# The span table of a graph network's edge loop: a partition all-reduce on GpSimd instead of transposes and a matmul on TensorE

## The chip, the cores and the metric

One core of a Trainium2 chip runs the program. The metric is the device time of one execution in microseconds (us), and the time given for a kernel is the median over its runs.

The engines have short names: PE is TensorE (PEld its weight loads), DVE is VectorE, ACT is ScalarE, POOL is GpSimd and SP is SyncE. A trailing q (POOLq) is an engine's sequencer, which reads the program ahead of the engine and keeps the waits on semaphores.

## The reference

Four graph layers are run over 1024 nodes of 128 features and 16384 edges. Each has the form "normalise, relu, layer, add to x". The first one is where the change is made:

```python
edge_index = jnp.stack([src, dst])
h = jnp.maximum(_layernorm(x, axis=-1), 0.0)
x = x + _L0_gnn_ref(h, edge_index, ...)
...
row, col = (edge_index[0], edge_index[1])
m = jnp.concatenate([x[row], x[col]], axis=1)
m = jax.nn.relu(m @ Wm1 + bm1)
m = jax.nn.relu(m @ Wm2 + bm2)
m_sum = jax.ops.segment_sum(m, row, num_segments=x.shape[0])
u_sum = _f_match(x)
h = jnp.concatenate([x, m_sum, u_sum], axis=1)
h = jax.nn.relu(h @ Wn1 + bn1)
out = jax.nn.relu(h @ Wn2 + bn2)
```

The second layer is an attention of three convolutions and four heads, `x @ W` with a bias `b` each. The third is a mean over the first ten neighbours, the fourth a weighted sum. These three don't gather edges one by one: they use dense 1024 x 1024 matrices (edge counts, kept edges, edge weights) that the edge loop of the first layer fills on the way.

## The kernel before

**Stages.** From 0 to 117 us the edges are counted and sorted by source block (eight blocks of 128 nodes), 128 steps of one-hot matmuls (L974). The products of `h` with the two halves of `Wm1` are stored to DRAM as two tables, `Ptab` and `Qtab`. From 119 to 510 us the edge loop runs over pairs: a pair is 256 sorted edges, two chunks of 128, and belongs to one source block. There are at most 72 pairs (`NPAIR`) and 144 chunks (`NCH`). From 510 us the rest runs: the node layer, the attention (L1152 to L1238, with POOL multiplying at L349), the mean and the weighted sum.

**The edge loop.** POOL gathers each pair with four indirect DMAs (L306), two from `Ptab` and two from `Qtab`, into one of two slots of `G`. It keeps one pair ahead: `gather(i, s)` (L311 to L321) waits for the pair's indices (`stg_ready`) and for the message of the pair that had the slot before (`msg_ready`), and reports the other slot's landing as `gathered`. DVE writes the next indices (`indices`, L571) and adds the two gathered halves into `MS` (`edge` in the profile; L726, L743 and L735), and signals `msg_ready`. PE transposes `MS` (L1017), ACT applies the relu (`m1_ready`), PE multiplies by `Wm2` (L1024 to L1026), and then adds one-hot products into the banks of the dense matrices (L1069, L1072) and the message sums (L1082). The matmul loop of a pair needs `m1_ready` of its own pair and `msg_ready` of the next one (L1052, L1053).

**The spans.** The dense matrices' columns are destination nodes in eight blocks of 128. The edges of a pair are also sorted by destination, so a pair touches only some of the eight. For each pair PE reads from `rngi` (L1060) one number, 8 x first block + last, and loops over these blocks only. `rngi` is made once, before the loop. DVE writes into `rngp` per edge the block and its mirror, masked where the chunk is not full (L681 to L683). A maximum over the two chunks (`rngm`, L684) leaves 72 columns of each kind. PE transposes both (L1009), so that a pair is a partition. DVE takes the maximum along the row (L698) and works the number out with 13 small operations on 72 x 1 (L700 to L713). PE turns the column `spanc` into a row (L1040), and DVE copies it into one partition of `rngi` (L723).

**What sets the order.** The program of each engine is written by hand and runs in that order. `Chain`/`link` makes DVE wait for each instruction's own completion. POOL's part ahead of the loop is this:

```python
eng.wait_ge(S("stg_ready"), 2)
for t in range(2):
    for k in range(2):
        rows(0, t, k)
g.sem_inc(S("gathered"), 1)
for t in range(2):
    for k in range(2):
        rows(1, t, k)
eng.wait_ge(S("slot0_landed"), 64)
g.sem_inc(S("gathered"), 1)
```

**The biases.** `bm1` (8 times, L951) and the attention's `bg` (8 times in each of three layers, L1201) are added on PE by a matmul of the 128 x 128 tile `first`, whose row 0 is ones and the rest zeros, with the bias broadcast to all partitions. `ones` is a 128 x 128 tile of ones.

Of the kernel before, what the change touches and what calls it, by code (L numbers as in the profile page):

```python
# [20 lines left out]
P = 128  # L21
# [34 lines left out]
def gnn_kernel(nc, I, out):  # L56
    ctx = ExitStack()
    with ctx:
        sems = {}

        def S(name):

            if name not in sems:
                sems[name] = ctx.enter_context(nc.semaphore(name))
            return sems[name]

        def sb(name, shape, dt=fp32):
            return ctx.enter_context(nc.sbuf_tensor(name, shape, dt))
# [79 lines left out]
        rngm = sb("rngm", [P, 2, NPAIR])  # L148
        rngf = sb("rngf", [NPAIR, 2])
        half_i = sb("half_i", [NPAIR, 1], i32)  # L150
        nfrom = sb("nfrom", [NPAIR, 1])
        spanc = sb("spanc", [NPAIR, 1])
        rngi = sb("rngi", [1, NPAIR], i32)
        first = sb("first", [P, P])
# [133 lines left out]
        def _(eng):  # L288
# [38 lines left out]
            g.sem_inc(S("gathered"), 1)  # L327
            for t in range(2):
                for k in range(2):
                    rows(1, t, k)  # L330
# [194 lines left out]
        def _(eng):  # L525
# [53 lines left out]
            link(v.memset(first[:], 0.0))  # L579
            link(v.memset(first[0:1, :], 1.0))  # L580
# [93 lines left out]
            for slot in range(2):  # L674
# [8 lines left out]
            link(v.tensor_tensor(rngp[:, 0, :], sew0[:], valid[:], ALU.mult))  # L683
            v.tensor_reduce(rngm[:], rngp[:].rearrange("p a (g k) -> p a g k", k=2), AX.X, ALU.max)\  # L684
                .then_inc(S("spans_masked"), 1)
# [11 lines left out]
            eng.wait_ge(S("spans_turned"), 1)  # L697
            link(v.tensor_reduce(rngf[:], bank(7)[0:NPAIR, 0:2 * P].rearrange("g (a p) -> g a p", a=2), AX.X, ALU.max))  # L698
            least, most = rngf[:, 0:1], rngf[:, 1:2]
            link(v.tensor_scalar(most, most, 1.0, -1.0, ALU.max, ALU.add))  # L700
            link(v.tensor_scalar(least, least, -1.0, float(NB), ALU.mult, ALU.add))

            link(v.tensor_tensor(least, least, most, ALU.min))
            link(v.tensor_tensor(most, most, least, ALU.subtract))
            link(v.tensor_scalar(most, most, 2.0, None, ALU.add))
            link(v.tensor_copy(half_i[:], most))
            link(v.tensor_scalar(half_i[:], half_i[:], 1, None, ALU.arith_shift_right))
            link(v.tensor_copy(most, half_i[:]))
            link(v.tensor_scalar(nfrom[:], most, -2.0, float(NB), ALU.mult, ALU.add))
            link(v.tensor_tensor(nfrom[:], nfrom[:], least, ALU.min))  # L710
            link(v.tensor_scalar(most, most, 2.0, -1.0, ALU.mult, ALU.add))
            link(v.tensor_tensor(most, most, nfrom[:], ALU.add))
            v.scalar_tensor_tensor(spanc[:], nfrom[:], float(NB), most, ALU.mult, ALU.add).then_inc(S("spans_col"), 1)  # L713

# [7 lines left out]
            eng.wait_ge(S("spans_row"), 1)  # L722
            v.tensor_copy(rngi[:], bank(7)[0:1, 0:NPAIR]).then_inc(S("spans"), 1)  # L723
            eng.wait_ge(S("gathered"), 2)
            indices(2, 0)
            v.tensor_tensor(MS[:], G[:, 0, 0, :, :], G[:, 0, 1, :, :], ALU.add).then_inc(S("msg_ready"), 1)  # L726

# [199 lines left out]
        def _(eng):  # L927
# [17 lines left out]
            for b in range(NB):  # L945
# [5 lines left out]
                t.matmul(to[:, F2:2 * F2], first[:], bm1[:], start=False, stop=True).then_inc(S("PQ_done"), 1)  # L951
# [87 lines left out]
            eng.wait_ge(S("spans_col"), 1)  # L1039
# [260 lines left out]
```

## Time and profile before

| | |
|---|---|
| runs | 972.96, 972.91, 967.83 us; median 972.91 us |
| profiled execution | 972.96 us, its span 971.1 us |
| mean granted TensorE clock | 0.944 of full speed |
| edge loop | about 119 to 510 us |
| POOL busy | 479.3 us, of it 279.1 us in 280 gathers |
| PE busy | 807.5 us |

The span runs from the first to the last instruction on the core; 1.9 us of the execution's time lies around it. A row of the timeline gives start, duration, engine, line, operation and tiles, and in square brackets how long the engine had been idle and what released it ("issue" where the profile shows nothing that it waited for). The chain of waits follows the work that ended last back in time, from releaser to releaser.

### The profile page before, as it was taken

The numbers are of one execution on the slowest core, as the hardware profiler recorded it, in microseconds if no ns is written. First come the engines' busy times: TensorE is split into PE (matmuls) and PEld (weight loads), VectorE is DVE, ScalarE is ACT, GpSimd is POOL, SyncE is SP. The second block draws the span as 40 slices with busy tenths as digits, with TensorE's granted clock in tenths as the row PEclk, the third lists the DMA queues.
The fourth block names the chain that finished last, engine by engine and source line by source line (L and its number), as shares of the span: only waits on it lengthen the run. The fifth ranks groups of instructions, "written<-read, shape, count | busy, mean of one in ns | idle before, by whom it ended". The sixth has DMA issues, their size and how long they took to land.

```text
span 971.1 us, 17402 instructions
## 1 busy us (share of the span) xinstructions
PE 807.5 (83%) x4968; PEld 529.0 (54%) x4969; DVE 682.3 (70%) x1922; ACT 512.7 (53%) x972; POOL 479.3 (49%) x372
## 2 busy tenths in 40 slices
PE   2999859898989999889887966998789976997547
PEld 2778448687868787768774453332423232321533
DVE  7999965666666666665657069995799759986351
ACT  2410036565656565655654216996398846995000
POOL 0000077676767676767660003994079803994000
PEclk9999979999999999999999988999889988999659
DMA  2300033232323233323241000000000000000000
GB/s 76 107 6 0 6 99 101 88 103 90 99 81 103 89 100 92 98 81 101 90 94 44 0 1 1 0 1 0 1 0 1 0 1 0 1 1 1 1 1 22
DMA packets 23696, 43.19 MB, mean 44 GB/s; under 512 B 7025, under 2 KB 14194, under 8 KB 23666
## 3 DMA queue, kind: packets, MB, share of 16 engines
q0 software_dynamic: 13440, 36.72, 12.9%
q1 hardware_dynamic: 10226, 6.11, 2.1%
q8 instruction: 15, 0.25, 0.1%
q14 instruction: 15, 0.12, 0.0%
HBM read 40.18 MB, written 2.62 MB: 44 GB/s over the span
## 4 chain that ended last, share of the span: by engine, by line
PE 40%; POOL 18%; DVE 17%; issue 16%; ACT 4%; DMA 3%; DVEq 2%; POOLq 1%; ACTq 0%
POOL G L306 11%; PE PS L1217 10%; PE PS L974 7%; POOL G L349 5%; PE PS L1114 3%; PE PS L1152 3%; POOL edge L349 2%; DMA G<-Qtab,stg 2%; DVE edge L735 2%; DVE scratch L821 2%; PE PS L1263 2%; DVE hots L821 2%; PE PS L1246 1%; PE PS L1082 1%; PE PS L1090 1%
## 5 line engine op out<-in xcount | busy, mean ns | idle before, releaser
L306 POOL DMA_INDIRECT G<-Ptab,stg x140 | 135.5, 968 | 144.2 <-DVE stg L571 78.3
L306 POOL DMA_INDIRECT G<-Qtab,stg x140 | 143.6, 1026 | 42.7 <-issue 27.7
L349 POOL TENSOR_TENSOR G<-cntf,CT 128x1024 f32<-128x1024 f32 x30 | 71.7, 2390 | 166.1 <-ACT cntf L501 162.2
L402 ACT ACTIVATE hots<-hots,sew 128x128 bf16<-128x128 bf16 x408 | 126.6, 389 | 49.4 <-PE PS L1031 43.4
L1217 PE MATMUL PS<-G,HX 128*33 128x512 f32 x264 | 127.4, 616 | 24.2 <-POOL G L349 20.1
L414 ACT ACTIVATE late<-PS 128x512 f32<-128x512 f32 x68 | 40.6, 597 | 87.3 <-PE PS L1026 87.3
L1217 PEld LDWEIGHTS PS<-G,HX 128*33 128x33 f32 x264 | 26.5, 113 | 109.8 <-issue 57.1
L773 DVE TENSOR_SCALAR OHd<-early,dstf 128x1024 bf16<-128x1024 f16 x136 | 60.4, 486 | 33.2 <-PE PS L1031 32.8
L1025 PE MATMUL PS<-Wm,edge 128*128 128x256 f32 x272 | 82.2, 384 | 0.0
L1026 PE MATMUL PS<-Wm,edge 128*128 128x256 f32 x272 | 81.4, 381 | 0.0
L1082 PE MATMUL PS<-scratch,late 128*128 128x128 f32 x544 | 75.5, 282 | 0.0
L1072 PE MATMUL PS<-OHd,hots 128*128 x852 | 71.2, 219 | 0.0
L821 DVE CUSTOM_DVE_ANT_0 hots<-PS,n1T 128x1024 bf16<-128x1024 f32 x48 | 58.5, 1219 | 16.4 <-PE PS L1152 16.4
L974 PE MATMUL PS<-CT,late 128*128 128x288 f32 x256 | 69.6, 418 | 0.0
L571 DVE TENSOR_SCALAR stg<-gidx (+1 forms) x72 | 19.1, 266 | 70.8 <-POOLq L320 66.0
L1082 PEld LDWEIGHTS PS<-scratch,late 128*128 128x128 f32 x544 | 66.1, 192 | 0.0
L662 DVE SCALAR_TENSOR_TENSOR CT<-iota,CT 128x288 f32<-128x288 f32 x128 | 65.6, 513 | 0.0
L1069 PE MATMUL PS<-OHd,OHc 128*128 x284 | 62.3, 219 | 3.1 <-DVE OHc L760 3.0
L349 POOL TENSOR_TENSOR G<-hnT,CT 128x1024 f32<-128x1024 f32 x24 | 57.4, 2392 | 7.3 <-ACT hnT L501 7.2
L1217 PE MATMUL PS<-edge,HX 128*33 128x512 f32 x120 | 56.8, 595 | 4.0 <-ACT OHd L485 2.0
L1072 PEld LDWEIGHTS PS<-OHd,hots 128*128 128x128 bf16 x852 | 59.0, 98 | 0.5
L821 DVE CUSTOM_DVE_ANT_0 scratch<-PS,n1T 128x1024 bf16<-128x1024 f32 x48 | 58.5, 1219 | 0.0
(310 smaller groups left out, 1778.2 us busy)
## 6 DMA issues: line engine op xcount, KB each, us to landing
G<-Ptab,stg POOLq DMA_INDIRECT x140
G<-Qtab,stg POOLq DMA_INDIRECT x140
Ptab<-BT SPq DMA_DIRECT2D x1, 1024.0 KB, 4.7
Qtab<-BT SPq DMA_DIRECT2D x1, 1024.0 KB, 7.7
G<-in_L_gnn_Wn SPq DMA_DIRECT2D x1, 1024.0 KB, 5.4
x<-in_x SPq DMA_DIRECT2D x1, 512.0 KB, 4.2
Wm<-in_L_gnn_Wm SPq DMA_DIRECT2D x2, 256.0 KB
out_x<-x SPq DMA_DIRECT2D x1, 512.0 KB, 3.2
```

The lines of the kernel that those rows point to most:

```text
L306: g.indirect_dma_start(out=G[:, s, t, k, :], out_offset=None, in_=(Ptab, Qtab)[t], in_offset=bass.IndirectOffsetOnAxis(ap=stg[:, s, 2 * t ...
L349: g.tensor_tensor(EC[n % RINGS], Eb[pooled(n) % RINGS], CT[:, n % NB, :], ALU.mult)\
L402: a.activation(OHe[:, k, j, :], OHs[:, k, :], ACT.Copy, scale=sew[:, j, bass.ds(2 * g + k, 1)])
L662: v.scalar_tensor_tensor(KV[:, u, :, :], iota[:].unsqueeze(1).to_broadcast([P, 2, NCH]), hi[:, t:t + 1], carried[:, :, t:t + 1].to_broadca ...
L821: v.tensor_tensor_reduce(junk[n % 2], bank(Srow(hd), 2), mask[:, i, :], 1.0, 2 * FAR, ALU.add, ALU.max, Sx[:, i, hd:hd + 1]).then_inc(S("g ...
L974: t.matmul(bank(5)[:, 0:2 * NCH], OHlo[:, i % RING, :], KV[:, i % RING, :, :].rearrange("p k c -> p (k c)"), start=(i == 0), stop=(i == T ...
L1025: t.matmul(to, m1T[:, k, :], Wm2[:, 0, :], start=False, stop=False)
L1026: return t.matmul(to, m1T[:, 2 + k, :], Wm2[:, 1, :], start=False, stop=True)
L1069: t.matmul(PS[:, bass.ds(at, P)], OHc[:, k, :], dst, start=False, stop=False, skip_group_check=True)
L1072: t.matmul(PS[:, bass.ds(at + 2 * BANK, P)], OHe[:, k, j, :], dst, start=False, stop=False, skip_group_check=True)
L1082: last = t.matmul(bank(4)[:, f * P:(f + 1) * P], m2s[:, k, f * P:(f + 1) * P], OHs32[:, k, :], start=False, stop=False, skip_group_check=True)
L1217: last = t.matmul(bank(half)[0:C + 1, :], HX[:, j, hd, :], EC[n % RINGS][:, half * BANK:(half + 1) * BANK], start=(j == 0), stop=(j == NB ...
```

## The change

The 128 x 288 values of `rngp` are no longer reduced by DVE and PE. POOL takes the maximum over the partitions in one `partition_all_reduce`, which stands in its program between the gathers of pair 0 and those of pair 1, behind a wait for `spans_masked`. The result is in all partitions of `rngm`. DVE then takes the maximum over the two chunks and does the 13 small operations on 128 x 72 in place of 72 x 1, and writes `rngi` directly; all of it now stands behind the first message. The two transposes and the matmul on PE go, with three semaphores. The bias matmuls read one row of `ones` and one row of the bias; `first` and its two memsets go.

```diff
-        rngm = sb("rngm", [P, 2, NPAIR])
-        rngf = sb("rngf", [NPAIR, 2])
...
-        rngi = sb("rngi", [1, NPAIR], i32)
-        first = sb("first", [P, P])
+        rngm = sb("rngm", [P, 2, NCH])
+        rngf = sb("rngf", [P, 2, NPAIR])
+        rngi = sb("rngi", [P, NPAIR], i32)
+        nfrom = sb("nfrom", [P, NPAIR])
...
             g.sem_inc(S("gathered"), 1)
+            eng.wait_ge(S("spans_masked"), 1)
+            g.partition_all_reduce(rngm[:].rearrange("p a c -> p (a c)"), rngp[:].rearrange("p a c -> p (a c)"),
+                                   P, bass.bass_isa.ReduceOp.max).then_inc(S("spans_reduced"), 1)
             for t in range(2):
...
-            link(v.memset(first[:], 0.0))
-            link(v.memset(first[0:1, :], 1.0))
...
-            link(v.tensor_tensor(rngp[:, 0, :], sew0[:], valid[:], ALU.mult))
-            v.tensor_reduce(rngm[:], rngp[:].rearrange("p a (g k) -> p a g k", k=2), AX.X, ALU.max)\
-                .then_inc(S("spans_masked"), 1)
+            v.tensor_tensor(rngp[:, 0, :], sew0[:], valid[:], ALU.mult).then_inc(S("spans_masked"), 1)
...
-            eng.wait_ge(S("spans_turned"), 1)
-            link(v.tensor_reduce(rngf[:], bank(7)[0:NPAIR, 0:2 * P].rearrange("g (a p) -> g a p", a=2), AX.X, ALU.max))
...
-            v.scalar_tensor_tensor(spanc[:], nfrom[:], float(NB), most, ALU.mult, ALU.add).then_inc(S("spans_col"), 1)
-
...
-            eng.wait_ge(S("spans_row"), 1)
-            v.tensor_copy(rngi[:], bank(7)[0:1, 0:NPAIR]).then_inc(S("spans"), 1)
             eng.wait_ge(S("gathered"), 2)
             indices(2, 0)
             v.tensor_tensor(MS[:], G[:, 0, 0, :, :], G[:, 0, 1, :, :], ALU.add).then_inc(S("msg_ready"), 1)
+            eng.wait_ge(S("spans_reduced"), 1)
+            link(v.tensor_reduce(rngf[:], rngm[:].rearrange("p a (g k) -> p a g k", k=2), AX.X, ALU.max))
+            link(v.tensor_scalar(rngf[:, 1, :], rngf[:, 1, :], 1.0, -1.0, ALU.max, ALU.add))
...
+            v.scalar_tensor_tensor(rngi[:], nfrom[:], float(NB), rngf[:, 1, :], ALU.mult, ALU.add)\
+                .then_inc(S("spans"), 1)
...
-                t.matmul(to[:, F2:2 * F2], first[:], bm1[:], start=False, stop=True).then_inc(S("PQ_done"), 1)
+                t.matmul(to[:, F2:2 * F2], ones[0:1, :], bm1[0:1, :], start=False, stop=True).then_inc(S("PQ_done"), 1)
...
-            eng.wait_ge(S("spans_masked"), 1)
-            for a in range(2):
-                last = t.transpose(bank(7)[0:NPAIR, a * P:(a + 1) * P], rngm[:, a, :], ident[:])
-            last.then_inc(S("spans_turned"), 1)
...
-            eng.wait_ge(S("spans_col"), 1)
-            t.matmul(bank(7)[0:1, 0:NPAIR], spanc[:], ident[0:NPAIR, 0:NPAIR], start=True, stop=True)\
-                .then_inc(S("spans_row"), 1)
...
-                    last = t.matmul(to[:, 0:D], first[:], bg[:, l, :], start=False, stop=True)
+                    last = t.matmul(to[:, 0:D], ones[0:1, :], bg[0:1, l, :], start=False, stop=True)
```

On POOL, ahead of the edge loop, this stands before, in the order of issue. L306 is the gather into `G`, L333 opens the loop, ISA is an instruction that the listing doesn't know by name:

```order
L300 TENSOR_LOAD tabs [waits tabs]
L300 ISA x2
L306 DMA G<-Ptab,stg 128x256 [waits stg_ready,indices_ready,tables_stored]
L306 DMA G<-Ptab,stg 128x256
L306 DMA G<-Qtab,stg 128x256 x2
L306 DMA G<-Ptab,stg 128x256 x2
L306 DMA G<-Qtab,stg 128x256 x2
L333 UNCONDITIONAL_BRANCH [waits slot0_landed]
```

And this stands there now (the gather's line is L303):

```order
L297 TENSOR_LOAD tabs [waits tabs]
L297 ISA x2
L303 DMA G<-Ptab,stg 128x256 [waits stg_ready,indices_ready,tables_stored]
L303 DMA G<-Ptab,stg 128x256
L303 DMA G<-Qtab,stg 128x256 x2
L326 ISA
L326 ISA rngm<-rngp 128x288 [waits spans_masked]
L303 DMA G<-Ptab,stg 128x256 x2
L303 DMA G<-Qtab,stg 128x256 x2
L333 UNCONDITIONAL_BRANCH [waits slot0_landed]
```

Two instructions have come between the gathers of pair 0 and pair 1. The second is the reduce; the first has no operand, and the build puts it there to load the reduce's code. A second one of that kind now stands on POOL behind the loop, ahead of the first multiplication of the attention (L349), where there was none:

```order
L333 COMPARE_AND_BRANCH
L336 REGISTER_ALU
L349 ISA [waits slot1_landed,slot0_landed]
L349 TENSOR_TENSOR G<-cntf,CT 128x1024 [waits gat_exp]
L349 TENSOR_TENSOR G<-hnT,CT 128x1024 [waits gat_exp]
```

On DVE, between the sort's end and the second message, this is the place of the small operations before (the six rows between L701 and L712 are alike):

```order
L695 TENSOR_SCALAR OHd<-early,dstf 128x1024 x2
L698 TENSOR_REDUCE rngf<-PS 72x2 [waits spans_turned]
L700 TENSOR_SCALAR rngf<-rngf 72x1 [waits vector_chain]
L701 TENSOR_SCALAR rngf<-rngf 72x1 [waits vector_chain]
...
L713 SCALAR_TENSOR_TENSOR spanc<-nfrom,rngf 72x1 [waits vector_chain]
...
L723 CAST rngi<-PS 1x72 [waits spans_row]
L571 TENSOR_SCALAR stg<-gidx 128x4 [waits gathered]
L726 TENSOR_TENSOR edge<-G 128x512
L571 TENSOR_SCALAR stg<-gidx 128x4 [waits gathered]
L743 TENSOR_TENSOR edge<-G 128x512 [waits t_done]
```

And now, with the first message at L702 and the second at L736:

```order
L699 COPY rank<-sew 128x2 [waits vector_chain]
L571 TENSOR_SCALAR stg<-gidx 128x4 [waits gathered]
L702 TENSOR_TENSOR edge<-G 128x512
L704 TENSOR_REDUCE rngf<-rngm 128x144 [waits spans_reduced]
L705 TENSOR_SCALAR rngf<-rngf 128x72 [waits vector_chain]
...
L717 TENSOR_TENSOR rngf<-rngf,nfrom 128x72 [waits vector_chain]
L718 SCALAR_TENSOR_TENSOR rngi<-nfrom,rngf 128x72 [waits vector_chain]
L571 TENSOR_SCALAR stg<-gidx 128x4 [waits gathered]
L736 TENSOR_TENSOR edge<-G 128x512 [waits t_done]
```

The small operations have moved from ahead of the first message to between the first and the second.

## Rows read from the trace of the kernel before

**Rows 1.** The page: its span, and the chain's shares by engine.
```profile
span 971.1 us, 17402 instructions
...
PE 40%; POOL 18%; DVE 17%; issue 16%; ACT 4%; DMA 3%; DVEq 2%; POOLq 1%; ACTq 0%
```

**Rows 2.** Windows: busy us (x instructions) by engine, granted clock, DMA.
```profile
200.00:300.00 100.00, 89.92 (x825) 77.75 (x825) 63.63 (x241) 60.83 (x167) 70.87 (x72) 0.98 0.31 93
...
122.00:124.00 2.00, 0.00 (x0) 0.00 (x0) 1.85 (x7) 0.00 (x0) 1.62 (x2) 0.50 0.43 131
...
134.00:136.00 2.00, 2.00 (x9) 1.40 (x8) 0.09 (x1) 0.70 (x3) 1.70 (x2) 0.63 0.41 129
```

**Rows 3.** Timeline of POOL, first gathers: start, us, operation, idle before.
```profile
119.03 1.14 POOL L306 DMA_INDIRECT G<-Ptab,stg  x1 [78.34 <-DVE stg L571]
...
124.23 0.95 POOL L306 DMA_INDIRECT G<-Ptab,stg  x1 [0.30 <-issue]
...
127.99 0.95 POOL L306 DMA_INDIRECT G<-Qtab,stg  x1 [0.30 <-issue]
129.79 0.95 POOL L306 DMA_INDIRECT G<-Ptab,stg  x1 [0.85 <-DVE edge L726]
```

**Rows 4.** The chain of waits from 118 to 132 us: start, us, what.
```profile
125.88 0.06 POOLq L333
...
127.99 2.65 DMA G<-Qtab,stg
```

**Rows 5.** Timeline of DVE, from the sort's end to the second message.
```profile
119.20 0.23 DVE L682 TENSOR_SCALAR sew<-sew 128x144 f32<-128x144 f32 x1
119.47 0.31 DVE L683 TENSOR_TENSOR rngp<-sew,valid 128x144 f32<-128x144 f32 x1
119.82 0.45 DVE L684 TENSOR_REDUCE rngm<-rngp 128x144 f32<-128x288 f32 x1
...
122.84 0.40 DVE L698 TENSOR_REDUCE rngf<-PS 72x2 f32<-72x256 f32 x1
...
125.51 0.17 DVE L713 SCALAR_TENSOR_TENSOR spanc<-nfrom,rngf 72x1 f32<-72x1 f32 x1
...
128.26 0.15 DVE L571 TENSOR_SCALAR stg<-gidx 128x4 uint32<-128x4 int32 x1
128.33 0.67 DVE L726 TENSOR_TENSOR edge<-G 128x512 f32<-128x512 f32 x1
130.72 0.17 DVE L571 TENSOR_SCALAR stg<-gidx 128x4 uint32<-128x4 int32 x1 [1.71 <-POOLq L320]
```

**Rows 6.** The page's DMA issues: size, us from issue to landing.
```profile
Qtab<-BT SPq DMA_DIRECT2D x1, 1024.0 KB, 7.7
G<-in_L_gnn_Wn SPq DMA_DIRECT2D x1, 1024.0 KB, 5.4
```

**Rows 7.** Groups of POOL by form: busy us, mean ns, idle before.
```profile
L349 POOL TENSOR_TENSOR G<-cntf,CT 128x1024 f32<-128x1024 f32 x30 | 71.7, 2390 | 166.1 <-ACT cntf L501 162.2 <-PE PS L1217 3.8
...
L298 POOL MEMSET hn<- 128x1024 f32 x1 | 1.0, 952 | 37.6 <-PE PS L933 37.6
...
L290 POOL IOTA pid<- 128x1 f32 x1 | 0.1, 128 | 0.4 <-POOLq L1290 0.4
```

**Rows 8.** Timeline of POOL: the first multiplication of the attention.
```profile
597.48 2.40 POOL L349 TENSOR_TENSOR G<-cntf,CT 128x1024 f32<-128x1024 f32 x1 [90.89 <-ACT cntf L501]
```

**Rows 9.** Timeline of DVE at the start: the first use of x.
```profile
5.04 1.65 DVE L537 BATCH_NORM_STATS2 bst<-x 128x6 f32<-128x128 f32 x8 [1.69 <-DMA x<-in_x]
```

**Rows 10.** Timeline of PE: a bias matmul of each kind (x2), and what follows it.
```profile
33.66 0.59 PE L951 MATMUL PS<-bm,first 128*128 128x256 f32 x2
34.09 4.71 PE L974 MATMUL PS<-CT,late 128*128 128x288 f32 x18
...
586.47 0.38 PE L1201 MATMUL PS<-bg,first 128*128 128x128 f32 x2
586.70 1.88 PE L1152 MATMUL PS<-hT,Wx 128*128 128x512 f32 x4
```

More of the change, by code:

```diff
@@ L147, in gnn_kernel @@
         rngp = sb("rngp", [P, 2, NCH])
-        rngm = sb("rngm", [P, 2, NPAIR])
-        rngf = sb("rngf", [NPAIR, 2])
-        half_i = sb("half_i", [NPAIR, 1], i32)
-        nfrom = sb("nfrom", [NPAIR, 1])
-        spanc = sb("spanc", [NPAIR, 1])
-        rngi = sb("rngi", [1, NPAIR], i32)
-        first = sb("first", [P, P])
+        rngm = sb("rngm", [P, 2, NCH])
+        rngf = sb("rngf", [P, 2, NPAIR])
+        rngi = sb("rngi", [P, NPAIR], i32)
+        nfrom = sb("nfrom", [P, NPAIR])
         stg = sb("stg", [P, 2, 4], u32)
@@ L695, in _ @@
                 v.tensor_scalar(OHd[:, k, 0:N], iotaN[:], dstf[:, k:k + 1], None, ALU.is_equal)
-            eng.wait_ge(S("spans_turned"), 1)
-            link(v.tensor_reduce(rngf[:], bank(7)[0:NPAIR, 0:2 * P].rearrange("g (a p) -> g a p", a=2), AX.X, ALU.max))
[L699 to L712, printed above, removed]
-            v.scalar_tensor_tensor(spanc[:], nfrom[:], float(NB), most, ALU.mult, ALU.add).then_inc(S("spans_col"), 1)
             eng.wait_ge(S("sort_read"), 1)
@@ L726, in _ @@
             v.tensor_tensor(MS[:], G[:, 0, 0, :, :], G[:, 0, 1, :, :], ALU.add).then_inc(S("msg_ready"), 1)
+            eng.wait_ge(S("spans_reduced"), 1)
+            link(v.tensor_reduce(rngf[:], rngm[:].rearrange("p a (g k) -> p a g k", k=2), AX.X, ALU.max))
+            link(v.tensor_scalar(rngf[:, 1, :], rngf[:, 1, :], 1.0, -1.0, ALU.max, ALU.add))
+            link(v.tensor_scalar(rngf[:, 0, :], rngf[:, 0, :], -1.0, float(NB), ALU.mult, ALU.add))
+            link(v.tensor_tensor(rngf[:, 0, :], rngf[:, 0, :], rngf[:, 1, :], ALU.min))
+            link(v.tensor_tensor(rngf[:, 1, :], rngf[:, 1, :], rngf[:, 0, :], ALU.subtract))
+            link(v.tensor_scalar(rngf[:, 1, :], rngf[:, 1, :], 2.0, None, ALU.add))
+            link(v.tensor_copy(rngi[:], rngf[:, 1, :]))
+            link(v.tensor_scalar(rngi[:], rngi[:], 1, None, ALU.arith_shift_right))
+            link(v.tensor_copy(rngf[:, 1, :], rngi[:]))
+            link(v.tensor_scalar(nfrom[:], rngf[:, 1, :], -2.0, float(NB), ALU.mult, ALU.add))
+            link(v.tensor_tensor(nfrom[:], nfrom[:], rngf[:, 0, :], ALU.min))
+            link(v.tensor_scalar(rngf[:, 1, :], rngf[:, 1, :], 2.0, -1.0, ALU.mult, ALU.add))
+            link(v.tensor_tensor(rngf[:, 1, :], rngf[:, 1, :], nfrom[:], ALU.add))
+            v.scalar_tensor_tensor(rngi[:], nfrom[:], float(NB), rngf[:, 1, :], ALU.mult, ALU.add)\
+                .then_inc(S("spans"), 1)
             def message(g):
```

## The prediction

> **What bounds the kernel now.** I read the page first: a span of 971.1 us, whose chain runs 40% over PE, 18% over POOL and 17% over DVE [rows 1]. No engine bounds all of it, so only the stage that is touched matters. In the edge loop POOL issues 72 gathers in 100 us, 18 pairs at 5.56 us, with PE busy 89.9 of the 100 [rows 2]. PE can't start on a pair before its rows are gathered, and gathers run at most one pair ahead. So the loop's length hangs on the pace of pairs, and its place in time on when the first gathers go out. The change doesn't touch the pace; it touches the start.
>
> At the start POOL gathers pair 0 from 119.03 to 124.23 - 0.30 = 123.93 us and pair 1 from 124.23 on, a gather every 1.25 us, with only the 0.30 us of issue between them [rows 3]. The chain of waits says which of these is late: it goes over the last gather of pair 1, issued at 127.99, and its landing 2.65 us later [rows 4], on which DVE's second index copy at 130.72 and the second message behind it have waited [rows 5]. The small span operations on DVE stand beside this, from 122.84 to 125.68 [rows 5], on no chain. They have one effect that can be seen: DVE comes to the first message only at 128.33, without a pause, and POOL waits 0.85 us for it before the gathers of pair 2, at 129.79 in place of 129.24 [rows 3, 5].
>
> So the old way of making the table costs the path 129.79 - 129.24 = **0.55 us**. That is all that the change can take away there.
>
> **What is added on POOL.** The reduce and the instruction that loads its code stand between the gathers of pair 0 and pair 1. Behind them are queued all gathers from pair 1 on; the message of pair 1, PE's loop (which needs the message of the next pair) and so the whole of the rest wait for these. Nothing covers it: PE and ACT have no edge work until pair 1 lands. POOL's wait for `spans_masked` itself costs nothing: the last masking operation ends at 119.47 + 0.31 = 119.78, four microseconds ahead of POOL's coming to it at 123.93 [rows 3, 5].
>
> The code load, L: the trace has no such load in mid-run. The lower bound is the start of the kernel, where the build has an operand-less instruction too and POOL is idle 0.40 us ahead of its first iota [rows 7]. As an upper bound I take the slowest transfer of the page, 7.7 us [rows 6]. Code for all of POOL is a transfer of some size that nothing overlaps, so I take the row of one large transfer alone in its queue, **5.4 us** [rows 6].
>
> Here the Trainium skill bears ("GPSIMD Engine Reference", section 2.1): the first call of freshly loaded code pays about 6 us with no instruction to be seen. With 6 in place of 5.4 the sum would be 0.6 us more. No row here shows it.
>
> The reduce, R, over 128 partitions x 288 columns: POOL's memset of 1024 columns takes 952 ns and its multiplication of two tiles 2390 ns [rows 7]. One pass over 288 columns is then 0.27 us with one stream and 2390 x 288/1024 = 0.67 us with two. The lower bound is one single pass, 0.27 us. A tree of halvings over 128 partitions is 7 passes, 7 x 0.67 = **4.7 us**, and I take it, since a reduce must combine and move data between partitions, which no row here does in one pass. The upper bound inside the forecast's range is a reduce that goes through 16 partitions and then through 8 such groups one after the other, 15 + 7 = 22 passes, 14.8 us.
>
> **What is moved on DVE.** Gone ahead of the first message are 14 operations (122.84 to 125.68, 2.8 us), the copy of the row, and L684's 0.45 us [rows 5]. The first message is then no longer late, which gives the 0.55 us back. The 14 operations come back behind the first message, 72 columns wide. Let s be the start of pair 1's first gather, which the reduce's end sets. Before, s was 124.23, the sequencer passed on to the loop at 125.88, s + 1.65 [rows 3, 4], and that is when the first message may start. It ends 0.8 us later (index copy and 0.67), at s + 2.5. The span operations follow: the reduce over the two chunks like L684, 0.45, and 13 small ones, at a pace between the 0.19 of the narrow ones (13 steps from 122.84 to 125.51 take 2.67, of it 0.44 for the first) and the 0.27 from L682 to L683 with 144 columns [rows 5]. That is 2.9 to 4.0 us, so they end at s + 5.4 to s + 6.5. The second message may start when pair 1 has landed, 130.72 - 124.23 = s + 6.5 [rows 3, 5]. They are **hidden by that landing**, with 0 to 1.1 us to spare; with a pace of 0.30 they would be late by 0.35 us. PE needs the spans no earlier than the second message.
>
> **What goes on PE.** Two transposes and one small matmul, in a stretch in which PE sits idle and waits: from 122 to 124 us it is busy 0.00 us [rows 2]. Nothing. The granted clock is at 0.50 of full speed, the 1.2 GHz level, in that stretch and rises in the window 134 to 136 us, where PE has gathered pairs to work on [rows 2]. With the longer pause the rise comes later by as much as the pairs do; I add nothing for it.
>
> **The biases.** The matmuls keep their output columns; only the rows contracted go from 128 to 1. The trace has no matmul over one row. Over 128 rows L951 has a pace of 34.09 - 33.66 = 0.43 us and L1201 of 586.70 - 586.47 = 0.23 us [rows 10]. I take the same time as before, since the columns that stream are the same; the bound below is that they cost nothing (third rival). The two memsets of `first` end while DVE waits 1.69 us for x [rows 9]: nothing.
>
> **The second load.** The other operand-less instruction, behind the loop, comes at about 510 us. POOL then has 90.89 us of idle time until the first multiplication at 597.48 [rows 8], so 5.4 us are hidden, unless the load is made only when the code is first called.
>
> **The sum.** Against the profiled execution, 972.96 us, which is also the median to 0.05 us: + 5.4 (load) + 4.7 (reduce) - 0.55 (first message) = + 9.55, so **982.5 us**.
>
> **Rivals.**
>
> (a) *The second load is exposed.* If POOL fetches the code at the first call and not at the load instruction, the idle time ahead of 597.48 hides nothing. That multiplication is on the way to everything behind it. Time: 982.5 + 5.4 = 987.9 us. For it: nothing in the trace. Against it: at the kernel's start the first iota runs 0.128 us [rows 7]. The skill's sentence above can be read this way. Chance 0.13.
>
> (b) *A reduce that goes one by one.* With 22 passes the reduce takes 14.8 us: 972.96 + 5.4 + 14.8 - 0.55 = 992.6 us. If it went through all 128 partitions one by one, 127 x 0.67 = 85 us, it would be 1063 us. For it: POOL's own pace is slow, 2.33 ns a column against DVE's 0.67 us for 512 [rows 5, 7]. Chance 0.14, of it 0.05 beyond 996 us.
>
> The Trainium skill gives such a price ("GPSIMD Engine Reference", section 3.2): a reduce along the partition axis of [128, 2048] at 247,699 ns. As an estimate from it, 288 columns are 34.8 us, and the time would be 1012.6 us. Nothing here has measured it.
>
> (c) *The other side: one-row matmuls cost nothing.* Eight of L951 at 0.43 and 24 of L1201 at 0.23 would give back 3.4 + 5.5 = 8.9 us, if all of them lie on the path. Then the total is 982.5 - 8.9 = 973.6 us, not slower. It decides from the point where they give back more than half of their time, or where the reduce and load together are under 5.5 us. Against it: the streamed columns stay. Chance 0.03.
>
> (d) *The load and the reduce are both cheap.* At 0.40 and 0.27 us the total is 972.96 + 0.67 - 0.55 = 973.1 us. For it: the 0.40 us at the start. Against it: there the engine may have had this code already. With everything between this end and + 4.9 us: chance 0.13.
>
> (e) *Gathers go slower with other code loaded on POOL*, in 68 pairs. With 0.05 us more per gather, 272 x 0.05 = 13.6 us at most: 996 us. For it: gathers are POOL work of 0.95 us each [rows 3]. Against it: PE is nearly as busy as POOL in the loop, so a part would be hidden. Chance 0.04.
>
> **How the numbers follow.** The forecast has 0.53, (a) 0.13, (b) 0.14, (c) 0.03, (d) 0.13, (e) 0.04. The range goes from 973.1 (d) to 972.96 + 7.7 + 14.8 - 0.55 = 994.9, rounded to 973 to 995; outside are the far part of (b), half of (e) and a run below the old one, about 0.1 in all. A measurement of this kernel tells about 0.5%, 4.9 us, from no change. Slower by over that are the forecast, (a), (b) and (e): 0.84. Within it are (c) and most of (d): 0.14. Faster by over it: 0.02, since there is only 0.55 us to win on the gathers and (c) would have to be complete beside a cheap load.
>
> **What would show it.** On POOL, between the fourth and the fifth gather, a gap and a custom instruction, some 10 us together; pair 2's gathers following pair 1's without the 0.85 us wait; the second message at its landing, with the span operations ending ahead of it; edge loop and attention as long as before; the bias matmuls at 0.43 and 0.23 us. It is wrong if the gap is under 4 or over 20 us, if POOL's first multiplication in the attention waits for something other than ACT, or if gathers take more than 0.95 us.

## The result and the profile after

The changed kernel takes 1006.59 us (median of 4 runs, 1001.37 to 1009.88), the kernel before 972.29 us in the same comparison. The ratio is 1.036, 95% interval 1.030 to 1.041: 34 us slower, where 10 us were forecast, and outside the range. The profiled execution took 1007.37 us, and its span is 34.5 us longer than before [rows 1]:

```profile
span 1005.6 us, 17386 instructions
...
PE 44%; POOL 18%; issue 16%; DVE 14%; ACT 4%; DVEq 2%; DMA 1%; POOLq 1%; ACTq 0%
```

PE has gained share in the chain, DVE and DMA have lost it. A look at when the same work starts in both traces shows where the time went:

| | before, us | after, us | later by | added in the stage |
|---|---|---|---|---|
| first table product (L949, now L942) | 21.07 | 21.05 | 0.0 | |
| first sort matmul after the tables | 34.09 | 46.28 | 12.2 | 12.2 |
| first gather | 119.03 | 132.88 | 13.9 | 1.7 |
| first gather of pair 2 | 129.79 | 150.84 | 21.1 | 7.2 |
| node layer (L1114, now L1100) | 526.5 | 543.5 | 17.0 | -4.1 |
| first attention matmul (L1152, now L1138) | 577.80 | 594.97 | 17.2 | 0.2 |
| mean (L1246, now L1232) | 907.9 | 942.3 | 34.4 | 17.2 |

The reduce's place accounts for 7.2 us. The two big rows lie elsewhere: in the tables and in the attention, where the bias matmuls are.

**The reduce.** Timeline of POOL in the changed kernel, which answers to [rows 3]:

```profile
137.23 0.99 POOL L303 DMA_INDIRECT G<-Qtab,stg  x1 [0.30 <-issue]
144.22 1.17 POOL L326 PARTITION_ALL_REDUCE rngm<-rngp  x1 [6.00 <-issue]
145.60 1.19 POOL L303 DMA_INDIRECT G<-Ptab,stg  x1 [0.20 <-issue]
...
150.84 0.95 POOL L303 DMA_INDIRECT G<-Ptab,stg  x1 [0.30 <-issue]
```

Between the two pairs' gathers stand 6.00 us in which POOL waits for nothing that the profile shows, and a reduce of 1.17 us. The 0.85 us wait for the first message is gone. And the timeline of DVE, which answers to [rows 5]:

```profile
140.07 0.17 DVE L571 TENSOR_SCALAR stg<-gidx 128x4 uint32<-128x4 int32 x1 [1.58 <-POOLq L332]
140.15 0.68 DVE L702 TENSOR_TENSOR edge<-G 128x512 f32<-128x512 f32 x1
145.43 0.45 DVE L704 TENSOR_REDUCE rngf<-rngm 128x144 f32<-128x288 f32 x1 [4.60 <-POOL rngm L326]
...
149.14 0.23 DVE L718 SCALAR_TENSOR_TENSOR rngi<-nfrom,rngf 128x72 int32<-128x72 f32 x1
152.48 0.17 DVE L571 TENSOR_SCALAR stg<-gidx 128x4 uint32<-128x4 int32 x1 [3.11 <-POOLq L317]
```

The first message comes at pair 0's landing, while POOL still sits in the gap: POOL's sequencer gives the signal when pair 0 has landed, and so the message starts 145.60 - 140.07 = 5.5 us ahead of pair 1's first gather. The span operations start when the reduce is done; they take 149.14 + 0.23 - 145.43 = 3.9 us and are done 3.1 us ahead of the second index copy: hidden.

**The tables.** Timeline of PE, one of the eight blocks of 128 nodes, which answers to the first two of [rows 10]:

```profile
39.97 1.22 PE L942 MATMUL PS<-Wm,hT 128*128 128x256 f32 x2
40.98 1.06 PE L943 MATMUL PS<-Wm,hT 128*128 128x256 f32 x2
41.98 1.22 PE L944 MATMUL PS<-bm,ones 1*128 1x256 f32 x2
43.12 1.22 PE L942 MATMUL PS<-Wm,hT 128*128 128x256 f32 x2
```

A block takes 43.12 - 39.97 = 3.15 us. Before, a block took 3 x 0.43 = 1.29 us at the end of the stage and 3 x 0.85 = 2.55 us at its start. So not only the one-row matmul is slow; the untouched ones beside it are too, in all eight blocks.

**The attention.** Timeline of PE in the first layer, which answers to the other rows of [rows 10]:

```profile
599.24 0.50 PE L1186 MATMUL PS<-Wx,hT 128*128 128x136 f32 x2
599.67 0.48 PE L1187 MATMUL PS<-bg,ones 1*128 1x128 f32 x2
600.09 0.50 PE L1186 MATMUL PS<-Wx,hT 128*128 128x136 f32 x2
...
603.46 3.63 PE L1138 MATMUL PS<-hT,Wx 128*128 128x512 f32 x4
```

A product and its bias take 600.09 - 599.24 = 0.85 us, against 0.46 before. The four passes of L1138 behind them take 3.63 us, against 1.88 for the same four in [rows 10]. The windows of PE (busy us, instructions, granted clock, DMA share, GB/s) show why these are slow:

```profile
598.50:603.50 5.00, 5.00 (x26) 0.99 0.00 0
603.50:607.00 3.50, 3.50 (x6) 0.53 0.00 0
...
712.80:720.00 7.20, 7.20 (x15) 0.50 0.00 0
```

The granted clock falls to the 1.2 GHz level behind the alternating stretch in the first layer, and in the middle of it in the second. Before, PE had 1.00 in the same places. At the upper level the pairs are slow as well, and the weight loads (PEld) show something about it. First before, then now:

```profile
581.91 0.31 PEld L1201 LDWEIGHTS PS<-bg,first 128*128 128x128 f32 x2
582.03 0.38 PE L1201 MATMUL PS<-bg,first 128*128 128x128 f32 x2
...
599.67 0.29 PEld L1187 LDWEIGHTS PS<-bg,ones 1*128 1x128 f32 x2
```

Before, the bias's weight load starts 0.12 us ahead of its matmul, beside the matmul in front. Now it starts with its matmul, which stands above at 599.67 too: the load is no longer done in advance.

### The profile page after: what moved, and what is told of

Same layout as the page of the kernel before. It is cut to its first block, busy times and chain, and to the rows that moved or that the text cites. A ratio compares the mean times of both kernels' runs of the same rounds, so it can differ in the third digit from the quotient of the medians.

```text
span 1005.6 us, 17386 instructions
## 1 busy us (share of the span) xinstructions
PE 836.7 (83%) x4955; PEld 540.7 (54%) x4965; DVE 683.5 (68%) x1918; ACT 512.7 (51%) x972; POOL 478.4 (48%) x373
## 4 chain that ended last, share of the span: by engine, by line
PE 44%; POOL 18%; issue 16%; DVE 14%; ACT 4%; DVEq 2%; DMA 1%; POOLq 1%; ACTq 0%
POOL G L303 11%; PE PS L1203 10%; PE PS L967 7%; PE PS L1138 5%; POOL G L349 5%; PE PS L1100 3%; POOL edge L349 2%; DVE edge L728 2%; PE PS L1164 2%; PE PS L1249 2%; PE PS L1068 1%; PE PS L1232 1%; PE PS L1187 1%; PE PS L1186 1%; PE PS L1058 1%
## 5 line engine op out<-in xcount | busy, mean ns | idle before, releaser
L303 POOL DMA_INDIRECT G<-Ptab,stg x140 | 136.0, 972 | 142.4 <-DVE stg L571 78.0
L303 POOL DMA_INDIRECT G<-Qtab,stg x140 | 141.9, 1013 | 42.7 <-issue 27.4
L349 POOL TENSOR_TENSOR G<-cntf,CT 128x1024 f32<-128x1024 f32 x30 | 71.6, 2387 | 182.0 <-ACT cntf L501 178.1
L349 POOL TENSOR_TENSOR G<-hnT,CT 128x1024 f32<-128x1024 f32 x24 | 56.6, 2357 | 8.2 <-ACT hnT L501 8.2
L1138 PE MATMUL PS<-hT,Wx 128*128 128x512 f32 x96 | 59.0, 752 | 0.9 <-DVE n1T L802 0.8
```

Source lines behind the costliest of these rows:

```text
L303: g.indirect_dma_start(out=G[:, s, t, k, :], out_offset=None, in_=(Ptab, Qtab)[t], in_offset=bass.IndirectOffsetOnAxis(ap=stg[:, s, 2 * t ...
L349: g.tensor_tensor(EC[n % RINGS], Eb[pooled(n) % RINGS], CT[:, n % NB, :], ALU.mult)\
L1138: return t.matmul(bank(to + half), Wx[:, l, D + col:D + col + 1].to_broadcast([P, P]), hT[:, half * BANK:(half + 1) * BANK], start=True, s ...
```

## The experiments

Theory A: the one-row bias matmuls cost the missing time, through the change between one row and 128 rows (A1). Rival B: a one-row matmul is slow by itself. Rival C: the other code on POOL, or the reduce, disturbs the rest. Theories D, E and F are about the edge loop, which is some 2 to 3 us shorter in the kernels with the reduce. Differences are from the kernel before, measured beside each, and of medians unless it says "by the ratio".

**The two halves of the change, and the halves of the half.**

```diff
 e1_reduce_only (from the changed kernel)
-                t.matmul(to[:, F2:2 * F2], ones[0:1, :], bm1[0:1, :], start=False, stop=True).then_inc(S("PQ_done"), 1)
+                t.matmul(to[:, F2:2 * F2], first[:], bm1[:], start=False, stop=True).then_inc(S("PQ_done"), 1)
...
 e2_bias_only (from the kernel before; e3_bias_pq has the first pair of lines alone, e4_bias_gat the second)
-                t.matmul(to[:, F2:2 * F2], first[:], bm1[:], start=False, stop=True).then_inc(S("PQ_done"), 1)
+                t.matmul(to[:, F2:2 * F2], ones[0:1, :], bm1[0:1, :], start=False, stop=True).then_inc(S("PQ_done"), 1)
...
-                    last = t.matmul(to[:, 0:D], first[:], bg[:, l, :], start=False, stop=True)
+                    last = t.matmul(to[:, 0:D], ones[0:1, :], bg[0:1, l, :], start=False, stop=True)
```

> The all-reduce and the moved span operations alone; the bias matmuls read the tile `first` again. Theory A (the one-row bias matmuls cost the rest): the sort ends at 116.5 us as before, POOL has a gap of about 6 us ahead of the reduce of 1.2 us, and the time is that of before plus 6.0 + 1.2 + 0.3 - 0.55 = about 7 us, 979 us; a few us less if the edge loop's gain of 4 us in the changed kernel is its own. Rival C (other code on POOL disturbs the rest): 1000 us or more, with the sort late and the attention long.

> The kernel before, with only the bias matmuls changed to one row of `ones`. Theory A: the sort ends near 130 us, the attention's layers are longer by about 3, 7.5 and 7.5 us as in the changed kernel, and the time is 972 + 12 to 14 + 17 to 18 = 1001 to 1004 us. Rival C: 972 us.

> One-row bias matmuls for the two tables only (8 of them), the attention's as before. Theory A: 972 + 12 to 14 = 984 to 986 us, with all of it between 21 us and the sort's end. If the late part of the sort had a cause of its own, less.

> One-row bias matmuls in the attention only (24 of them). Theory A: 972 + 17 to 18 = 989 to 990 us. If layers 1 and 2 were slow because of something earlier in the changed kernel, 972 + 9 = 981 us.

| | median, us | before, us | ratio (95%) | difference |
|---|---|---|---|---|
| e1, reduce only | 974.32 | 970.51 | 1.005 (1.003 to 1.007) | +3.8 |
| e2, biases only | 997.90 | 970.51 | 1.031 (1.027 to 1.036) | +27.4 |
| e3, tables' biases | 984.90 | 970.51 | 1.017 (1.014 to 1.020) | +14.4 |
| e4, attention's biases | 983.49 | 970.51 | 1.014 (1.011 to 1.017) | +13.0 |

The two halves sum to 31.2 us, inside the interval of the whole (29.6 to 40 us). Rival C falls: without a single edit on POOL 27 of the 34 us are there. The tables met their number; the attention cost less than the 17 to 18 us expected from the changed kernel's trace. In e4's profiled execution the clock stayed up in the first layer: the four passes of L1152 behind the alternating stretch take 1.98 us there, and 3.36 and 3.78 in the other two layers, where the changed kernel has 3.63, 3.78 and 3.78. POOL in e1 (timeline) shows nearly the same gap as in the changed kernel, and its first gather comes at 118.97 us, where it was at 119.03:

```profile
123.31 0.99 POOL L304 DMA_INDIRECT G<-Qtab,stg  x1 [0.30 <-issue]
130.06 1.17 POOL L327 PARTITION_ALL_REDUCE rngm<-rngp  x1 [5.76 <-issue]
```

**What about a one-row matmul is slow: its neighbours.** Four kernels from the one before.

```diff
 e6_rows32 (e7_rows64 with 64 in place of 32; the same for the tables' biases)
-                    last = t.matmul(to[:, 0:D], first[:], bg[:, l, :], start=False, stop=True)
+                    last = t.matmul(to[:, 0:D], first[0:32, :], bg[0:32, l, :], start=False, stop=True)
...
 e8_gat_grouped (tables as before)
-                    t.matmul(to, hT[:, b * P:(b + 1) * P], Wx[:, l, :], start=True, stop=False)
-                    last = t.matmul(to[:, 0:D], first[:], bg[:, l, :], start=False, stop=True)
-                    if b in (5, 7):
-                        last.then_inc(S("gat_ext_done"), 1)
+                    t.matmul(to, hT[:, b * P:(b + 1) * P], Wx[:, l, :], start=(b % 3 == 0), stop=False,
+                             skip_group_check=True)
+                    if b in (5, 7):
+                        for c in range(0 if b == 5 else 6, b + 1):
+                            to = bank((4, 5, 2)[c // 3])[:, c % 3 * EXT:(c % 3 + 1) * EXT]
+                            last = t.matmul(to[:, 0:D], ones[0:1, :], bg[0:1, l, :], start=False, stop=(c % 3 == 2 or c == 7),
+                                            skip_group_check=True)
+                        last.then_inc(S("gat_ext_done"), 1)
...
 e11_double (the same for the tables' biases)
+                    t.matmul(to[:, 0:D], ones[0:1, :], bg[0:1, l, :], start=False, stop=False)
+                    last = t.matmul(to[:, 0:D], ones[0:1, :], bg[0:1, l, :], start=False, stop=True)
```

> One-row bias matmuls in the attention, but in groups: six products with Wx and then their six biases, then two and two. So PE changes between 128 rows and one row 4 times a layer and not 16. Theory A1 (each change between one row and 128 rows costs some 0.2 us, and the broken stream takes the clock down behind it): nearly all of the 13 us goes, 971 to 974 us. Rival B (a one-row matmul is slow by itself): they still take 0.4 us or more each, and 980 us or more.

> All 32 bias matmuls read 32 rows of `first` and of the bias (row 0 ones, the rest zeros, so the result is the same). If the cost lies in changing between matmuls of few rows and of 128, it is there with 32 rows too: 997 to 1000 us. If it is the single row that costs, 970 to 972 us.

> The same with 64 rows. If any change of the row count breaks the stream: 997 to 1000 us, with 0.4 us for a bias matmul of the attention. If only the smaller counts do: 970 to 972 us.

> The one-row bias matmul is issued twice in a row everywhere, so each bias is added twice (that part of the result is not the reference's). The number of changes between row counts is that of the changed kernel. Theory A1: a second one adds its own streaming only, 0.23 to 0.26 us at the upper clock level, 0.45 to 0.5 at the lower; 32 of them, mostly at the lower, add 10 to 14 us to the one-row kernel's 998, or less if the longer runs of the same kind let the clock rise. Rival B (a one-row matmul is slow by itself): each adds about as much as the first, 1.0 us in the tables and 0.4 to 0.75 in the attention, 20 us or more.

| | median, us | before, us | ratio (95%) |
|---|---|---|---|
| e8, attention grouped | 972.63 | 971.99 | 1.000 (0.999 to 1.001) |
| e6, 32 rows | 1006.39 | 972.00 | 1.036 (1.033 to 1.038) |
| e7, 64 rows | 990.44 | 972.00 | 1.019 (1.017 to 1.021) |
| e11, one row, twice (the result has each bias twice) | 1014.55 | 972.00 | 1.044 (1.040 to 1.048) |

Grouping took the attention's whole 13 us away with the one-row matmuls still there. PE in e8, timeline: twelve passes of six products, then twelve of six biases:

```profile
580.60 1.55 PE L1200 MATMUL PS<-Wx,hT 128*128 128x136 f32 x12
582.09 1.60 PE L1205 MATMUL PS<-bg,ones 1*128 1x128 f32 x12
583.62 1.98 PE L1152 MATMUL PS<-hT,Wx 128*128 128x512 f32 x4
```

A one-row bias there takes (583.62 - 582.09) / 6 = 0.255 us, against 0.23 with 128 rows [rows 10], and L1152 behind it runs at the old pace. With 64 rows, alternating, the pace is that of one row:

```profile
594.47 0.49 PE L1201 MATMUL PS<-bg,first 64*128 64x128 f32 x2
594.89 0.50 PE L1200 MATMUL PS<-Wx,hT 128*128 128x136 f32 x2
595.32 0.49 PE L1201 MATMUL PS<-bg,first 64*128 64x128 f32 x2
```

595.32 - 594.47 = 0.85 us, as in the changed kernel; and a block of the tables takes 3.15 us with 1, 32 and 64 rows alike. So rival B falls, and for the pace the number of rows matters little: what counts is the change. Each one costs (0.85 - 0.46) / 2 = 0.20 us at the upper clock level. The totals are not alike: 64 rows cost 18 us, 32 rows 34. They follow the clock. In e7's profiled execution the four passes of L1152 behind the stretch take 1.98 us in every layer, in e6's 3.42 and 3.78 in the last two. And the mean granted clock of e7's executions is 0.945 to 0.949; e6 has 0.939 in the one of 998.80 us and 0.929 in the three of 1003.91 to 1008.95 us. Whether 64 rows are what keeps the clock up more often is not shown. The doubled matmul added some 13 us to e2's ratio (1.044 against 1.031, on another chip), within the 10 to 14 of A1; a triple in its attention takes 605.85 - 604.78 = 1.07 us, 0.22 more than the pair's 0.85 and so one plain pace:

```profile
604.78 0.50 PE L1201 MATMUL PS<-Wx,hT 128*128 128x136 f32 x2
605.21 0.48 PE L1202 MATMUL PS<-bg,ones 1*128 1x128 f32 x2
605.53 0.38 PE L1203 MATMUL PS<-bg,ones 1*128 1x128 f32 x2
605.85 0.50 PE L1201 MATMUL PS<-Wx,hT 128*128 128x136 f32 x2
```

**The tables and the clock.** e15 groups the tables' one-row biases by two blocks; e9 and e10 give PE 56 matmuls ahead of its first work, e9 in the kernel before and e10 in e2.

```diff
 e15_pq_grouped (b over the eight blocks)
+                t.matmul(to[:, 0:F2], hT[:, b * P:(b + 1) * P], Wm1[:, 0, :], start=True, stop=False,
+                         skip_group_check=True)
+                t.matmul(to[:, F2:2 * F2], hT[:, b * P:(b + 1) * P], Wm1[:, 1, :], start=False, stop=False,
+                         skip_group_check=True)
+                if b % 2:
+                    for c in range(2):
+                        t.matmul(bank(2 + c)[:, F2:2 * F2], ones[0:1, :], bm1[0:1, :], start=False, stop=True,
+                                 skip_group_check=True).then_inc(S("PQ_done"), 1)
...
 e9_warm, e10_bias_warm
+            eng.wait_ge(S("vector_chain"), 3)
+            for i in range(56):
+                t.matmul(bank(7), onesb[:], onesT[:, 0:BANK], start=True, stop=True)
             eng.wait_ge(S("consts"), 1)
```

> One-row bias matmuls for the tables only, in groups: four products with Wm1, then two biases. Changes between row counts go from 16 to 8. If each change costs its 0.2 to 0.3 us and the longer even stretches (4 matmuls, 1.7 us) let the clock rise as before, the 14.4 us of the ungrouped one-row tables shrink to 2 to 4 us, 974 to 976 us, plus up to 2 us since ACT now gets banks in twos. If the clock stays at the lower level until the sort: 20 x 0.43 = 8 us and more remain, 980 us or more.

> The kernel before, and 56 matmuls of 512 bf16 columns from 2.6 us on, into a bank that nobody reads, while PE waits for the first work at 17 us. PE then should come to the table products at the upper clock level: the first ones take 0.43 us in place of 0.85, and the sort starts some 2.5 to 3 us sooner, 967.5 to 968 us. Rival: the sort is bound by DVE from the start, and nothing comes of it, 970.5 us.

> All biases with one row, as in the changed kernel, and the 56 matmuls ahead that had PE at the upper level until 17 us. If alternation holds the clock down, PE falls to the lower pace in the tables' stage and stays there: 997 us, 1 us less than without. If the stage was slow only because it began at the lower level: some 10 us less, 988 us.

e15: 975.24 against 972.36 us, ratio 1.005 (1.003 to 1.007): 2.9 us by the medians and 4.7 by the ratio, since two of its seven executions took over 979 us. A1 had 2 to 4, and up to 2 more. 14.4 us (16.2 by the ratio) have become 3 to 5 with the same eight one-row matmuls. Its timeline shows the clock rise within the stage, as in the kernel before: four passes of biases take 2.07 us, later 1.13. The trace's own record of the clock says the same: its first entry, the rise, stands at 26.3 us in the kernel before, at 29.8 in e15 and at 50.4 in the changed kernel.

```profile
24.71 2.07 PE L955 MATMUL PS<-bm,ones 1*128 1x256 f32 x4
...
33.45 1.13 PE L955 MATMUL PS<-bm,ones 1*128 1x256 f32 x4
```

e9: 971.40 against 971.99 us, ratio 0.9987 (0.9975 to 0.9998), 1.3 us faster by the ratio, where 2.5 to 3 were expected. In the profiled execution the warm-up holds for the transposes of `h`, 1.07 us for eight passes in place of 1.95, and then the table products start at the lower pace all the same:

```profile
2.51 13.75 PE L938 MATMUL PS<-CT,onesb 128*128 128x512 bf16 x56 [2.51 <-DVE CT L577]
...
17.69 1.07 PE L933 MATMUL PS<-ident,h 128*128 128x128 f32 x8
19.88 1.22 PE L952 MATMUL PS<-Wm,hT 128*128 128x256 f32 x2 [1.11 <-ACT hT L367]
```

e10: 999.74 against 972.36 us, ratio 1.030 (1.028 to 1.033). The median fits "alternation holds the clock down" (997 us expected, against 988 for the other). But its profiled execution took only 991.38 us (the others 999.10 to 1004.72), and there the warm-up did carry into the tables, and the alternating stream stayed at the upper level through all eight blocks:

```profile
19.77 0.70 PE L952 MATMUL PS<-Wm,hT 128*128 128x256 f32 x2 [1.11 <-ACT hT L367]
20.31 0.59 PE L953 MATMUL PS<-Wm,hT 128*128 128x256 f32 x2
20.83 0.69 PE L954 MATMUL PS<-bm,ones 1*128 1x256 f32 x2
21.46 0.70 PE L952 MATMUL PS<-Wm,hT 128*128 128x256 f32 x2
```

A block takes 1.69 us, 0.40 more than 1.29: two changes at 0.20 us, the same as in the attention. So in this execution alternation did not push the clock down in the tables once it was up; where the stage began at the lower level with alternation in it (the changed kernel, e2, e3, e6, e7, e11), PE stayed there until the sort. The three slower executions of e10 have no trace. Their mean granted clock is on record, 0.918 to 0.925 against 0.933 in the profiled one, so the clock was down for longer in them; that this was in the tables is inferred.

**The code load, and the edge loop.**

```diff
 e5_preload (from e1; e12_before_preload has the same lines in the kernel before)
             g.memset(hn[:], 0.0).then_inc(S("zeros_ready"), 1)
+            eng.wait_ge(S("zeros_ready"), 1)
+            g.partition_all_reduce(scratch[:, 0, 0:8], iota[:, 0:8], P, bass.bass_isa.ReduceOp.max)\
+                .then_inc(S("preloaded"), 1)
+            eng.wait_ge(S("preloaded"), 1)
...
 e14_spans_later (from the kernel before)
             v.tensor_tensor(MS[:], G[:, 0, 0, :, :], G[:, 0, 1, :, :], ALU.add).then_inc(S("msg_ready"), 1)
+            eng.wait_ge(S("spans_turned"), 1)
...
+            v.tensor_copy(rngi[:], bank(7)[0:1, 0:NPAIR]).then_inc(S("spans"), 1)
...
             transposes()
+            eng.wait_ge(S("spans_col"), 1)
+            t.matmul(bank(7)[0:1, 0:NPAIR], spanc[:], ident[0:NPAIR, 0:NPAIR], start=True, stop=True)\
+                .then_inc(S("spans_row"), 1)
```

> As the reduce alone, and with a reduce of 8 columns on POOL at 40 us, where POOL is idle for 78 us, so that the code is loaded there. If the gap of 5.8 us ahead of the reduce is the code load, it moves to 40 us and the real reduce costs 1.2 + 0.2 us of POOL: the first gather of pair 1 comes near 125.6 us in place of 131.4, and the time is 5.8 us less than with the reduce alone, some 968 to 969 us if the edge loop keeps the 3 us that it was shorter there. Rival: the gap is the reduce's own start and stays, 974 us.

> The kernel before with nothing but that reduce of 8 columns at 40 us, whose result nobody reads; the spans are made on DVE and PE as before. It asks why the edge loop was 3 us shorter with the reduce alone. Theory D (with the other code loaded the gathers go out more evenly): nine pairs from pair 3 to pair 12 take 46.1 us in place of 47.1, the loop is 3 us shorter, 967 to 968 us. Rival E (the first message comes early and the phase between POOL and DVE is another): the loop is as before, 970.5 us.

> The kernel before, its spans still made on DVE and PE, but the whole chain behind the first message: DVE's 14 operations after L726, PE's small matmul after the first transposes. It takes the 0.85 us wait of POOL away and asks what made the edge loop 3 us shorter where the reduce stands on POOL. Rival E (the early first message sets the phase): loop 3 us shorter, 967 to 968 us. Theory F (only the 0.55 us): 970 to 971.5 us, about 0.5 us less than before.

e5: 971.30 against 971.99 us, ratio 0.9995 (0.998 to 1.001). 968 to 969 us were expected. The gap has gone to where POOL is idle, and the real reduce stands in the row with no wait at all:

```profile
47.09 0.42 POOL L298 PARTITION_ALL_REDUCE scratch<-iota  x1 [7.29 <-issue]
...
123.56 1.13 POOL L331 PARTITION_ALL_REDUCE rngm<-rngp  x1
124.86 0.96 POOL L308 DMA_INDIRECT G<-Ptab,stg  x1 [0.16 <-issue]
```

So the 6 us are paid once, ahead of the first call, as a load of code would be. Against e1 the ratio is lower by 0.0053, 5 us, of the 5.8 that the moved gap should give. e12: 972.06 against 971.99 us: loading the code alone changes nothing; theory D falls. e14: 972.03 against 972.00 us, ratio 0.9994 (0.998 to 1.001): theory E's 3 us are not there, and F's 0.55 us can't be told from nothing. From the first gather of pair 3 to the last gather the edge loop took 370.5 us before, 371.4 in e12 and 369.8 in e14, but 368.2 in the changed kernel, 367.6 in e1 and 367.9 in e5. Over all profiled executions it is 369.3 to 373.1 us without the reduce and 367.6 to 368.8 with it, one trace each. So what makes it shorter comes with the reduce, and neither the code on POOL (e12) nor the moved message (e14, and e16 with 372.7) is enough for it. Nor does the clock order them: behind the loop's first microseconds the changed kernel, e1 and e14 have no stretch at the lower level, and e5 has four. This stays open.

**Versions from what was found.** e13 is e5 with the warm-up, e16 is e14 with the warm-up; the biases use `first` in both.

> The candidate: the reduce on POOL with its code loaded early, the bias matmuls with `first`, and the warm-up. Measured apart, -0.5 us (not clear of zero) and -1.2 us against the kernel before: together 970 to 971 us where that takes 972, at best 3 us less if the profiled execution's 966.3 us span is its own.

> The other candidate: nothing on POOL, the old spans behind the first message, and the warm-up. Apart they gave -0.6 (not clear of zero) and -1.2 us: together 970 to 971 us.

e13: 968.43 against 972.36 us, ratio 0.9967 (0.9956 to 0.9977), 3.2 us faster by the ratio. e16: 969.42 against 972.36 us, ratio 0.9974 (0.9964 to 0.9983), 2.5 us. Both gains are small and clear of zero, and the two can't be told from each other. They come out above the sums of their parts, 1.8 and 1.8 us by the ratios, but the intervals overlap, so that is not shown. In e16's profiled execution the warm-up carried into the tables:

```profile
19.93 0.70 PE L951 MATMUL PS<-Wm,hT 128*128 128x256 f32 x2 [1.11 <-ACT hT L367]
```

## Why the prediction was wrong

**The step that failed** is the one on the biases: "I take the same time as before, since the columns that stream are the same; the bound below is that they cost nothing". A single one-row matmul does take about the same (0.255 against 0.23 us, e8). But the step priced the instruction and not its place between 128-row neighbours. It had a bound on one side only, and rival (c) used that side; a price above zero was never written down. In its place the runs showed 27.4 us (e2): 14.4 in the tables and 13.0 in the attention, where the term was 0. In the tables 16 changes at (3.15 - 2.55) / 2 = 0.30 us are 4.8 us, and the rest is the lower clock level held for 18 more of the 24 pairs of matmuls (a row of the timeline each), 0.42 us each, 7.6 us, with 1.7 us at the sort's start. In the attention 16 changes a layer at 0.20 are 9 to 10 us in three layers if all lie on the path, and the fallen clock behind them is the rest. What happens inside a change the runs don't show beyond the weight load that is no longer done in advance.

The Trainium skill has a rule that bears on this ("TensorEngine Tiling (Array Packing)", Tiling Modes, Key Properties): changing the tiling mode drains TensorE. The modes that it lists (Tiling Modes, Available Configurations) have tiles of 128, 64 and 32 rows. The kernels ask for no tile, so that the rule reaches these matmuls is an inference and no run here shows it. The trace would agree: 0.20 us a change in the attention with one row and with 64, and nearly nothing when the same matmuls stand in a group.

The other terms:

- *The code load*, forecast 5.4 us: 6.00 - 0.30 = 5.7 us of gap beyond the ordinary issue. Right in size. The Trainium skill's figure of about 6 us ("GPSIMD Engine Reference", section 2.1) fits as well.
- *The reduce*, forecast 4.7 us: 1.17 us, over-sized by a factor of four. It is less than two of the passes of 0.67 us that the tree of seven was added up from; what the instruction does inside, no row shows. Rival (b) falls. So does the 34.8 us estimated from the Trainium skill's price of a `tensor_reduce` along the partition axis ("GPSIMD Engine Reference", section 3.2), which is another instruction; for this one the measurement decides.
- *The first message*, forecast -0.55 us: pair 2's first gather starts 150.84 - 145.60 = 5.24 us after pair 1's, before 5.56. The first gather after the reduce takes 1.19 us in place of 0.95, so 5.56 - 5.24 = 0.3 us are left of the gain.
- *The span operations hidden*: right, 3.9 us against 2.9 to 4.0, with 3.1 us to spare where 0 to 1.1 were forecast. The spare time was too small by a step of its own: the prediction let the first message start 1.65 us behind pair 1's first gather, and it started 5.5 us ahead of it, at pair 0's landing.
- *Two transposes and a matmul on PE at nothing, and the two memsets*: nothing contradicts it. The first table product starts at 21.07 us before and 21.05 now; no run takes these away alone.
- *The sum on POOL*, forecast 9.55 us: 7.2 us at pair 2, 3.8 us by e1's medians (2.9 to 6.3 by the ratio) at the end, since the edge loop gave some 3 us back. No step forecast that, and it is unexplained. So two errors met in this sum: a reduce 3.5 us too dear and a loop 3 us shorter, both the same way.
- *Rival (a), the second load exposed*: no. POOL's first multiplication waited for ACT:

```profile
617.50 2.38 POOL L349 TENSOR_TENSOR G<-cntf,CT 128x1024 f32<-128x1024 f32 x1 [92.55 <-ACT cntf L501]
```

- *Rival (e), slower gathers*: no. Their median duration is 947 and 949 ns, before 947 and 950.

The direction was right, but for the wrong part: what was forecast to cost 10 us cost 4, and what was forecast at nothing cost 27. The part that was reasoned through would have given 974.3 us in place of 982.5, within the 4.9 us that the prediction counts as no change; that the kernel came out clearly slower is luck.

## What to carry to other kernels

Price an instruction in its row and not alone: ask what stands on either side of it on its engine and whether the stream goes on across it. On PE, a matmul over fewer rows saved nothing here (0.255 us with one row, 0.23 with 128) and broke the stream of 128-row ones at each border. So keep the row count the same along a stream (one row of ones with zeros below it does that), or put the small ones together in a group. Give every edit that you cost at nothing a bound above zero too, above all where it is repeated in a stage in which its engine is on the chain. And where an engine needs new code, call it once while it is idle.

## What was not expected of the hardware

- A change between 128 and fewer contracted rows cost 0.20 us at the upper clock level (one row in the changed kernel and e10, 64 in e7) and 0.30 us at the lower (1, 32 and 64 rows in the tables), for 128 to 256 fp32 columns. Behind a change the weight load started with its matmul and not 0.12 us ahead of it.
- In the attention the granted clock fell to the 1.2 GHz level (0.50 to 0.53 in the windows) in and behind the alternating stretch with PE busy for the whole of it: being busy in the profile's sense didn't keep the level. It didn't fall every time: in e7 in none of the three layers, in e2, e4 and e6 in two.
- The granted clock reads 1.00 in every window from the start to 115 us, in both kernels, also where the pace of the matmuls is that of the lower level (0.85 us in place of 0.43). The traces' record of the clock has its first entry at 26.3 us before and at 50.4 us now, where the pace rises, and none ahead of it. Up to the first entry the pace tells the level, not the clock column.
- A warm-up until about 16 us carried PE's upper level into the tables in some profiled executions and not in others (e10 and e16 against e9 and e13, where the tables started at the lower pace).
- An all-reduce over 128 partitions x 288 columns takes 1.17 us, over 8 columns 0.42 to 0.59 us (e5, e12, e13); ahead of the first call stood 5.8 to 7.3 us once, which the runs ascribe to loading its code.
